# One-hot blocks that pick a set of seven table blocks, one GAT column of 28

## The chip, the cores and the metric

The kernel runs on one core of one Trainium2 chip. The metric is the device time of one execution in microseconds; a time is the median of several runs. The core has a matrix engine (TensorE, PE in the profile), a vector engine (VectorE, DVE), a scalar engine (ScalarE, ACT), a general engine that here issues the indirect DMAs (GpSimd, POOL), and a queue that issues plain DMAs (SyncE, SP).

## What is computed

A graph of 6,250 nodes and 100,000 edges, sorted by destination, goes through a chain of graph layers. After a first relational layer come five graph attention (GAT) layers, then one dot-product attention layer and three multi-head layers. The five GAT layers are those that the change touches:

```python
def _gat_layer(x, src, dst, W, a_src, a_dst, b, n):
    h = x @ W
    al = h @ a_src
    ar = h @ a_dst
    logit = jax.nn.leaky_relu(al[src] + ar[dst], SLOPE)
    alpha = _segment_softmax(logit, dst, n)
    out = jax.ops.segment_sum(alpha[:, None] * h[src], dst, num_segments=n)
    return out + b
...
for _ in range(4):
    x = _gat_layer(x, src, dst, W_std, a_src_std, a_dst_std, b_std, n)
    x = jax.nn.gelu(x, approximate=False)
xcat = jnp.concatenate([in_x, x], axis=1)
return _gat_layer(xcat, src, dst, W_skip, a_src_skip, a_dst_skip, b_skip, n)
```

For each edge the row of its source node, `h[src]` with `al[src]`, has to be fetched from a table of the nodes.

## The kernel before

**Tiling.** The edges lie on 128 partitions, 784 in a row on each (`KT`), worked off in 28 chunks (`CHUNKS`) of 28 columns (`K`). A column is 128 edges, one on each partition. The node table has 6,272 rows, seen as 49 blocks (`C`) of 128; for GAT a row is 66 numbers wide (`TW`), and the table is in SBUF as `g.proj` and in DRAM as `g.d_t66`. Each layer is a node stage (`nodes`, which makes the table) and an edge stage (`edges`), one behind the other.

**Two ways to fetch a column.** The first `KG` columns of a chunk are gathered by POOL, one indirect DMA for each column (`gather`, L788), 128 rows of 264 bytes, into `rows[:, b]` of two buffers. POOL goes on to the next chunk when the vector engine has read the buffer (`rows_used`, set by L1106) and has copied that chunk's indices (`idx_ready`, L1037). The last `X` = 3 columns (`COLS = {"gat": 3}`) don't go through DRAM. The table stays in SBUF as three bf16 parts whose sum is the fp32 value (`split`, made once for a layer by L827, L972, L830 and L976). PE spreads the keys of a column over all partitions (L892), the vector engine compares them with the numbers of the table's rows and so makes 49 one-hot blocks of 128 x 128 (`one_hots`, L1015), and PE multiplies each with its table block and adds them up (`columns`, L899, 49 matmuls of 198 wide for one column). ScalarE copies the lowest part out of PSUM (L868), and the vector engine adds the three parts into `rows` (L1128, L1129).

**Order.** A chunk on the vector engine is: wait for the gathered columns and for `cols_taken`, copy the indices of the chunk after next (L1037) and its keys (L1039), work out logits, running maxima and factors (L1070 to L1105), weigh the rows (L1106), scan them (L1122), take the one-hot columns of the next chunk (L1128, L1129), and make the one-hot blocks for the chunk after that (L1015). The order on each engine is written out by hand; semaphores tie them. The first chunk of a layer has all its columns gathered, since no one-hot column is ready for it, and the last two chunks make no new blocks (`more`). So in one GAT edge stage POOL issues 28 * 25 + 3 = 703 gathers, and the vector engine makes 27 * 3 = 81 one-hot comparisons. In the rows below, the tile names `wide` and `turned` are the two shared pieces of SBUF in which the tiles of a layer lie: `wide` has `hot`, `split` and the state, `turned` has `rows`; `banks` is PSUM, `d_t` the node table in DRAM, `d_b` the values of the destination nodes, and `d_e` the states that the edge stage writes.

Of the kernel before, what the change touches and what calls it, by code (L numbers as in the profile page):

```python
# [21 lines left out]
I32 = mybir.dt.int32  # L22
BF16 = mybir.dt.bfloat16
# [4 lines left out]
P = 128  # L28
# [3 lines left out]
K = 28  # L32
# [182 lines left out]
def prepare(nc, g, a, ph, banks, tiles, halves, b_rows):  # L215
# [19 lines left out]
    nonempty = ph.sbuf("nonempty", [P, C])  # L235
    sums = ph.sbuf("sums", [P, 4, C])
    bnd = ph.sbuf("bnd", [P, 8])
    gat_wT = ph.sbuf("gat_wT", [D, D + 2 * D])
    gat_a = ph.sbuf("gat_a", [D, 4])
    ps_hist, ps_cum, ps_tot, ps_w = (banks[:, i] for i in range(2, 6))  # L240
# [56 lines left out]
    def _(v):  # L297
# [60 lines left out]
        def table_row(out, ids, lo, lo_f, hi_f):  # L358
            link(nc.vector.tensor_scalar(lo, ids, P - 1, None, ALU.bitwise_and))
            link(nc.vector.tensor_tensor(hi_f, ids, lo, ALU.subtract))  # L360
            link(nc.vector.tensor_scalar(lo_f, lo, float(C), None, ALU.mult))
            link(nc.vector.scalar_tensor_tensor(out, hi_f, 1.0 / P, lo_f, ALU.mult, ALU.add))

        v.wait_ge(s["loaded"], 16 * LOADS)
        table_row(g.src[:, 0:KT], src_i[:], lo_i[:], lo_f[:], hi_f[:])
        link(nc.vector.memset(g.src[:, KT:], 0))
        table_row(g.dst0[:], dst_i[:, 1:2], lo_i[:, 0:1], lo_f[:, 0:1], hi_f[:, 0:1])
        link(nc.vector.scalar_tensor_tensor(g.key[:], typ_i[:], float(NP), g.src[:, 0:KT], ALU.mult, ALU.add))

# [253 lines left out]
NG = 7  # L623
GC = C // NG
GROUPS = [(j * GC, (j + 1) * GC) for j in range(NG)]
COLS = {"gat": 3}
HOTS = 2


def edge_tiles(kind, update=False, clear=None, **_):  # L630

    X = COLS.get(kind, 0)
    H = NH if kind == "multi" else 1
    R = D + 2 * H
    TW = {"gat": D + 2, "dot": 2 * D, "multi": 2 * D + DE if update else 2 * D}[kind]
    BW = {"gat": 1, "dot": D, "multi": D + DE if update else D}[kind]
    EW = DE if kind == "multi" else 1
    tiles = dict(b_rows=[P, K, BW], b_f=[P, 2, BW, K], values=[P, 2, R, K], state=[P, 2, K, R],
                 prod=[P, K, D if kind != "gat" else 1], e_rows=[P, 2, K, EW],
                 e_T=[P, K // 4 if kind == "multi" else 1, P], pre=[P, K, EW], sq=[P, K, EW],  # L640
                 zeros=[P, K if clear is not None else 1, 96])
    if X:
        tiles.update(hot=[P, HOTS, C, P // 2], split=[P, C, 3 * TW // 2])
    return dict(rows=[P, 2, K, TW]), tiles


def edges(nc, g, ph, banks, rows, tiles, ready, kind, a=None, update=False, clear=None):
# [37 lines left out]
    else:  # L685
# [5 lines left out]
    s = ph.signals("pool_steps sp_steps we_read state_init dve_link logits_done exps_done loaded e_turned e_copied "  # L691
                   "e_product we_product pre_ready gelu_done centred squared var_ready rooted tail_saved "
                   "b_loaded b_turned spread_done mask_ready factors_wide states_done states_turned zeros_set "
                   "split_hi split_rest split_mid split_done keys keys_turned hot_made cols_done low_copied cols_taken",
                   "idx_ready e_loaded gathered rows_used stored e_ready e_stored", "edge_")
    rows = rows["rows"]
    b_rows, b_f, values, state, prod, e_rows, e_T, pre, sq, zeros = (
# [11 lines left out]
    prime = ph.sbuf("prime", [1, 4])  # L709
    if X:  # L710
        key_f = ph.sbuf("key_f", [P, X])
        low = ph.sbuf("low", [P, X, TW])
        hot, split = tiles["hot"].bitcast(BF16), tiles["split"].bitcast(BF16)
        rest = flat(tiles["state"].rearrange("p b k r -> p (b k) r"))[:, 0:C * TW].rearrange("p (c w) -> p c w", w=TW)
        ps_key = banks[:, 0, 0:X * P].rearrange("p (x e) -> p x e", e=P)
        ps_col = banks[:, 1:1 + X, 0:3 * TW]
    ps_eT, ps_em, ps_we, ps_same, ps_w, ps_keep = (
        banks[:, 0], banks[:, 1:3], banks[:, 3], banks[:, 4], banks[:, 5], banks[:, 6:8])

    same_w = ps_same[:, 0:MR * K].rearrange("p (f k) -> p f k", k=K)  # L720
    weights = ps_w[:, 0:H * K].rearrange("p (h k) -> p h k", k=K)
# [81 lines left out]
    def _(act):  # L803
# [20 lines left out]
        if X:  # L824
            act.wait_ge(ready["result_copied"], ready["copied"])
            for c0, c1 in GROUPS:
                nc.scalar.copy(split[:, c0:c1, 0:TW], g.proj[:, c0:c1, 0:TW]).then_inc(s["split_hi"], 1)  # L827
            for j, (c0, c1) in enumerate(GROUPS):
                act.wait_ge(s["split_rest"], j + 1)
                nc.scalar.copy(split[:, c0:c1, TW:2 * TW], rest[:, c0:c1, :]).then_inc(s["split_mid"], 1)  # L830
        act.wait_ge(s["state_init"], 1)
        widen_mask(0)
        for b in range(2):
# [4 lines left out]
        def one(t, b, more):  # L838
# [24 lines left out]
            wide.then_inc(s["factors_wide"], 1)  # L863
            if update:
                turn_e(2 * chunk + 2)
            if X and (more or b == 0):
                act.wait_ge(s["cols_done"], X * (chunk + 1))
                nc.scalar.copy(low[:], ps_col[:, :, 2 * TW:]).then_inc(s["low_copied"], 1)  # L868

            act.wait_ge(s["spread_done"], (PARTS + 1) * (chunk + 1) + 1)  # L870
            turn_b(chunk + 2, b)

# [11 lines left out]

    @block.tensor
    def _(pe):
        def columns(n, nb):

            pe.wait_ge(s["keys"], n)
            pe.wait_ge(s["hot_made"], X * (n - 1) + 1)  # L890
            for i in range(X):
                mm = nc.tensor.matmul(ps_key[:, i, :], key_f[:, i:i + 1].to_broadcast([P, P]), g.ident[:],  # L892
                                      start=True, stop=True)
            mm.then_inc(s["keys_turned"], 1)
            pe.wait_ge(s["cols_taken"], n)
            for i in range(X):
                pe.wait_ge(s["hot_made"], X * (n - 1) + i + 2)
                for c in range(C):
                    mm = nc.tensor.matmul(ps_col[:, i, :], hot[:, (X * (nb + 1) + i) % HOTS, c, :], split[:, c, :],  # L899
                                          start=c == 0, stop=c == C - 1)  # L900
                mm.then_inc(s["cols_done"], 1)

        if X:
            pe.wait_ge(s["split_done"], len(GROUPS))
            columns(1, 1)
            with pe.Fori(0, LOOPS - 1) as t:
                for b in range(2):
                    columns(2 * t + b + 2, b)
        if not multi:
            return  # L910
        pe.wait_ge(s["loaded"], 16 * (3 if update else 1))
# [43 lines left out]
                if update:  # L955
                    old_product(chunk + 1, 1 - b, t + b)

    LINKS = {"gat": 6, "dot": 7, "multi": 13 if update else 6}[kind] + (1 if X else 0)

    @block.vector  # L960
    def _(v):
# [4 lines left out]
        if X:  # L966
            v.sem_inc(s["cols_taken"], 1)
            v.sem_inc(s["hot_made"], 1)
            nc.vector.tensor_copy(key_f[:], g.src[:, K + KG:2 * K]).then_inc(s["keys"], 1)
            for j, (c0, c1) in enumerate(GROUPS):  # L970
                v.wait_ge(s["split_hi"], j + 1)
                nc.vector.tensor_tensor(rest[:, c0:c1, :], g.proj[:, c0:c1, 0:TW], split[:, c0:c1, 0:TW],  # L972
                                        ALU.subtract).then_inc(s["split_rest"], 1)
            for j, (c0, c1) in enumerate(GROUPS):
                v.wait_ge(s["split_mid"], j + 1)
                nc.vector.tensor_tensor(split[:, c0:c1, 2 * TW:], rest[:, c0:c1, :], split[:, c0:c1, TW:2 * TW],  # L976
                                        ALU.subtract).then_inc(s["split_done"], 1)
        v.wait_ge(ready["spread_done"], 16 * C)
        v.wait_ge(ready["seeded"], 16)
# [25 lines left out]
            mask = ps_same[:, 0:PW * K]  # L1005
            nc.vector.tensor_tensor_scan(part, mask, part, 0.0, ALU.mult, ALU.add).then_inc(s["spread_done"], 1)  # L1006

        def one_hots(n, nb, first=False):

            v.wait_ge(s["keys_turned"], n)  # L1010
            for i in range(X):
                place = (X * (nb + 1) + i) % HOTS
                if not first or i >= HOTS:
                    v.wait_ge(s["cols_done"], X * (n - 1) + i + 1 - HOTS)
                nc.vector.tensor_tensor(hot[:, place], mid(ps_key[:, i, :], C), bc(g.row[:], P),  # L1015
                                        ALU.is_equal).then_inc(s["hot_made"], 1)

        for i in range(PARTS):
            spread_part(0, 0, 0, i, g.seed[:, seed0:seed0 + BW])
        if X:  # L1020
            one_hots(1, 1, True)

        def one(t, b, more):
            chunk = 2 * t + b
# [11 lines left out]

            nc.vector.tensor_copy(idx[:, b], g.src[:, bass.ds((chunk + 2) * K, K)]).then_inc(s["idx_ready"][b], 1)  # L1037
            if X and more:
                nc.vector.tensor_copy(key_f[:], g.src[:, bass.ds((chunk + 2) * K + KG, X)]).then_inc(s["keys"], 1)  # L1039
            if update:  # L1040

                e = e_rows[:, b]
# [81 lines left out]
            last.then_inc(s["states_done"], 1)  # L1124
            v.wait_ge(s["states_done"], chunk + 1)
            if X and (more or b == 0):
                v.wait_ge(s["low_copied"], chunk + 1)
                link(nc.vector.tensor_tensor(low[:], low[:], ps_col[:, :, TW:2 * TW], ALU.add))  # L1128
                nc.vector.tensor_tensor(rows[:, 1 - b, KG:K, :], low[:], ps_col[:, :, 0:TW],  # L1129
                                        ALU.add).then_inc(s["cols_taken"], 1)  # L1130
            if X and more:
                one_hots(chunk + 2, b)
            assert link.n == LINKS or not more, (kind, update, link.n)

        pairs(v, one)
# [401 lines left out]
def build(nc, a, out):  # L1537
    g = Graph()
    with ExitStack() as ctx:
        def sb(name, shape, dt=F32):  # L1540
            return ctx.enter_context(nc.sbuf_tensor(name, shape, dt))
# [9 lines left out]
        g.same, g.cut = sb("same", [P, KT + 2 * K]), sb("cut", [P, KT])  # L1551
        g.src = sb("src", [P, KT + 2 * K], I32)
        g.key = sb("key", [P, KT])
        g.attention = sb("attention", [P, 2, C])
        g.pass_cut = sb("pass_cut", [68, P])
        g.dst0, g.idx_join = sb("dst0", [P, 1], I32), sb("idx_join", [P, 1], I32)
# [112 lines left out]
```

## Time and profile before

| | us |
|---|---|
| median of 3 runs | 11793.48 |
| the runs | 11783.34, 11793.48, 11793.88 |
| the profiled execution | 11821.53 |
| its span, first to last instruction | 11819.8 |
| TensorE clock granted, mean | 0.618 of full speed |

The profile is of one execution, 28.05 us above the median; what it shows is summed against its own time. Busy time is the time in which an engine executes an instruction; for the indirect DMAs of POOL that is the time in which it makes the descriptors, and the time until the data has landed is not in it. The idle time in front of an instruction stands in square brackets with what ended it; "issue" says that the profile knows nothing that the engine waited for.

### The profile page before, as it was taken

What the parts mean: (1) busy time and instruction counts of PE and PEld (TensorE: products, weight loads), DVE (VectorE), ACT (ScalarE), POOL (GpSimd) and SP (SyncE); (2) the same over time, 40 slices, a digit from 0 to 9 for tenths busy, and PEclk for the clock granted to TensorE, in tenths of its full rate; (3) what the DMA queues carried; (4) which work ended last, traced back from release to release, by engine and by line L of the source; (5) the groups of instructions that cost most, each with busy time, mean ns of one, the idle gap of its engine ahead of it and who ended that gap; (6) DMA issues with size and microseconds to landing.
All of it is one profiled execution on the core that took longest, in us unless ns stands there. A gap on an engine that the chain in (4) does not pass through costs nothing. (4 is left out here: it accounts for less than half of the span.)

```text
span 11819.8 us, 97262 instructions
## 1 busy us (share of the span) xinstructions
PE 4147.6 (35%) x29516; PEld 3800.7 (32%) x29516; DVE 8321.7 (70%) x10164; ACT 3015.9 (26%) x3540; POOL 8795.2 (74%) x8439
## 2 busy tenths in 40 slices
PE   5343435553553455355345510002111322242222
PEld 5333424443553444345344410001111322232222
DVE  6333339995995999599689945554555588858887
ACT  1010111112112111211211122222232345535553
POOL 7888867777776777677677767776777677767775
PEclk7555557776776777677677755555555555555555
DMA  5333332221221222122133323332333344434442
GB/s 180 33 36 33 33 60 53 59 57 38 60 56 44 53 56 60 38 60 56 45 94 100 105 80 118 114 117 82 121 116 118 107 139 150 149 105 144 147 149 89
DMA packets 573927, 1019.95 MB, mean 86 GB/s; under 512 B 307908, under 2 KB 372392, under 8 KB 562600
## 3 DMA queue, kind: packets, MB, share of 16 engines
q0 software_dynamic: 382624, 403.21, 18.4%
q1 hardware_dynamic: 139398, 305.47, 7.5%
q10 hardware_dynamic: 51842, 310.55, 6.5%
q8 instruction: 25, 0.41, 0.0%
q14 instruction: 38, 0.31, 0.0%
HBM read 601.44 MB, written 430.03 MB: 87 GB/s over the span
## 5 line engine op out<-in xcount | busy, mean ns | idle before, releaser
L788 POOL DMA_INDIRECT turned<-d_t,idx x6651 | 6531.3, 982 | 2026.7 <-issue 2011.8
L899 PE MATMUL banks<-wide 128*128 128x198 bf16 x19845 | 2172.5, 279 | 2099.6 <-DVE wide L1015 2099.1
L899 PEld LDWEIGHTS banks<-wide 128*128 128x128 bf16 x19845 | 2015.0, 111 | 2252.3 <-DVE wide L1015 2003.9
L1015 DVE TENSOR_TENSOR wide<-banks,row 128x6272 bf16<-128x6272 f32 x405 | 2688.2, 6682 | 18.1 <-PE banks L899 16.8
L615 POOL DMA_INDIRECT d_acc<-work,idx x784 | 1239.9, 1582 | 251.2 <-issue 233.2
L875 ACT COPY wide<-wide 128x1848 f32<-128x1848 f32 (+1 forms) x252 | 924.3, 3668 | 1219.9 <-DVE wide L1122 1219.9
L919 PE MATMUL banks<-ident,wide 128*128 128x128 f32 x994 | 284.2, 434 | 2611.3 <-DVE wide L1067 1392.4
L919 PEld LDWEIGHTS banks<-ident,wide 128*128 128x128 f32 x994 | 188.5, 231 | 2684.4 <-ACT wide L808 1155.4
L1122 DVE TENSOR_TENSOR_SCAN wide<-banks,wide 128x224 f32<-128x224 f32 (+1 forms) x1008 | 1024.1, 1078 | 5.8
L857 ACT ACTIVATE banks<-factors 128x28 f32<-128x28 f32 (+1 forms) x252 | 55.7, 221 | 3620.8 <-DVE factors L1095 3620.8
L1037 DVE COPY idx<-src 128x28 int32 x252 | 51.2, 203 | 1305.5 <-DMA turned<-d_t,idx 1305.1
L1106 DVE TENSOR_TENSOR wide<-turned,banks 128x1792 f32<-128x1792 f32 x252 | 847.5, 3363 | 0.0
L1006 DVE TENSOR_TENSOR_SCAN wide<-banks,wide 128x448 f32<-128x448 f32 (+1 forms) x725 | 624.1, 901 | 41.2 <-ACT banks L812 32.9
L1506 POOL DMA_INDIRECT wide<-d_e,idx_last x441 | 429.1, 973 | 145.2 <-issue 131.7
L817 ACT COPY wide<-wide 128x28 f32<-128x28 f32 (+2 forms) x270 | 516.7, 1914 | 33.5 <-DMA wide<-d_b 33.4
L528 DVE CAST idx<-idx_f 128x28 int32<-128x28 f32 x28 | 5.3, 190 | 736.6 <-DMA d_acc<-work,idx 736.2
L544 PE MATMUL banks<-ident,key_f 128*128 128x128 f32 x1568 | 254.1, 338 | 662.5 <-DVE key_f L493 662.5
L1453 PE MATMUL banks<-ident,tail 128*65 128x128 f32 (+1 forms) x9 | 4.1, 461 | 1333.6 <-DVE wide L1234 1333.6
L544 PEld LDWEIGHTS banks<-ident,key_f 128*128 128x128 f32 x1568 | 245.2, 247 | 671.1 <-DVE key_f L493 667.3
L1453 PEld LDWEIGHTS banks<-ident,tail 128*65 128x65 f32 (+1 forms) x9 | 1.5, 167 | 1336.0 <-DVE wide L1234 1336.0
L1075 DVE TENSOR_TENSOR wide<-turned,wide 128x448 f32<-128x448 f32 x448 | 408.5, 974 | 0.0
L554 PE MATMUL banks<-b_f,hots 128*128 128x64 f32 x1568 | 341.4, 405 | 157.8 <-DVE b_f L509 90.9
(286 smaller groups left out, 7689.5 us busy)
## 6 DMA issues: line engine op xcount, KB each, us to landing
d_e<-wide ACTq DMA_DIRECT2D x168, 924.0 KB
turned<-d_t,idx POOLq DMA_INDIRECT x6651
d_e<-wide ACTq DMA_DIRECT2D x84, 1008.0 KB
wide<-d_b SPq DMA_DIRECT2D x60, 1344.0 KB
wide<-d_b SPq DMA_DIRECT2D x60, 896.0 KB, 4.6
wide<-d_edge SPq DMA_DIRECT2D x86, 448.0 KB, 6.5
d_b<-wide SPq DMA_DIRECT2D x28, 1344.0 KB, 4.8
d_b<-zeros ACTq DMA_DIRECT2D x1, 25088.0 KB, 75.3
```

The lines of the kernel that those rows point to most:

```text
L544: mm = nc.tensor.matmul(ps_key[i % 2][:, (k - k0) * P:(k - k0 + 1) * P], key_f[:, b, k:k + 1].to_broadcast([P, P]), g.ident[:], start=True ...
L615: gp.indirect_dma_start(g.d_acc[r][:, :], offset(idx[:, b, k:k + 1]), sums[:, b, k, :], None, compute_op=ALU.add).then_inc(added[b][r], 16)
L788: gp.indirect_dma_start(rows[:, b, k, :], None, table[:, :], offset(idx[:, b, k:k + 1])).then_inc(s["gathered"][b], 16)
L817: nc.scalar.copy(b_f[:, b], b_rows[:].rearrange("p k f -> p f k")).then_inc(s["b_turned"], 1)
L875: nc.scalar.copy(state[:, b], values[:, b].rearrange("p f k -> p k f")).then_inc(s["states_turned"], 1)
L899: mm = nc.tensor.matmul(ps_col[:, i, :], hot[:, (X * (nb + 1) + i) % HOTS, c, :], split[:, c, :], start=c == 0, stop=c == C - 1)
L919: mm = nc.tensor.transpose(ps_eT[:, (q - q0) * P:(q - q0 + 1) * P], e_columns(b, q), g.ident[:])
L1006: nc.vector.tensor_tensor_scan(part, mask, part, 0.0, ALU.mult, ALU.add).then_inc(s["spread_done"], 1)
L1015: nc.vector.tensor_tensor(hot[:, place], mid(ps_key[:, i, :], C), bc(g.row[:], P), ALU.is_equal).then_inc(s["hot_made"], 1)
L1106: nc.vector.tensor_tensor(V[:, 0:D, :].rearrange("p (h d) k -> p h d k", h=H), G[:, :, v0:v0 + D].rearrange("p k (h d) -> p h d k", h=H), ...
L1122: last = nc.vector.tensor_tensor_scan(flat(V[:, f0:f1, :]), flat(keep[:, m:m + f1 - f0, :]), flat(V[:, f0:f1, :]), 0.0, ALU.mult, ALU.add)
L1506: gp.indirect_dma_start(st[:, c, :], None, states[:, :], offset(g.idx_last[:, c:c + 1])).then_inc(s[f"collected{j}"], 16)
```

## The change

- One column of 28 instead of three is picked by one-hot blocks (`COLS = {"gat": 1}`), so POOL gathers 27 columns of a chunk and the first chunk's 28th.
- The 49 table blocks are seen as 7 sets (`SETS`) of 7 blocks (`SET`). A one-hot block names the set and the row in it, not the block: `one_hots` compares the keys with `first_rows`, 7 numbers in place of 49. Its output is 7 x 128 = 896 elements on each partition where there were 6,272.
- PE multiplies such a block with the 7 table blocks of the set side by side (7 x 66 = 462 wide), for each of 7 sets and each of the 3 bf16 parts: 21 matmuls of 462 wide for a column. All three parts add up in PSUM, so ScalarE's copy of the low part and the two additions go.
- In PSUM each edge then has 7 candidate rows. The vector engine makes a mask of 7 (`member`, from `g.iota` and `g.in_set`), multiplies (`found`), and sums over the 7 with a reduction into `rows`.
- The number of the block in its set (`g.in_set`) and the row to compare with (`g.set_row`) are worked out once in `prepare` for all chunks: two memsets and five small operations.
- `split` is laid out by part, so that the 7 blocks of a set lie side by side; `key_f` is copied from `g.set_row`.

```diff
@@ prepare @@
         table_row(g.src[:, 0:KT], src_i[:], lo_i[:], lo_f[:], hi_f[:])
         link(nc.vector.memset(g.src[:, KT:], 0))
+        link(nc.vector.memset(g.in_set[:], 0.0))
+        link(nc.vector.memset(g.set_row[:], 0.0))
+        columns = hi_f.rearrange("p (c k) -> p c k", k=K)[:, :, K - PICKED:]
+        link(nc.vector.tensor_scalar(set_i[:], columns, 37.0 / P, None, ALU.mult))
+        link(nc.vector.tensor_scalar(set_i[:], set_i[:], 8, None, ALU.logical_shift_right))
+        link(nc.vector.tensor_scalar(set_f[:], set_i[:], float(SET), None, ALU.mult))
+        link(nc.vector.scalar_tensor_tensor(g.in_set[:, 0:CHUNKS, :], columns, 1.0 / P, set_f[:],
+                                            ALU.mult, ALU.subtract))
+        link(nc.vector.tensor_tensor(g.set_row[:, 0:CHUNKS, :], set_f[:],
+                                     lo_f.rearrange("p (c k) -> p c k", k=K)[:, :, K - PICKED:], ALU.add))
...
-COLS = {"gat": 3}
-HOTS = 2
+COLS = {"gat": 1}
+PICKED = max(COLS.values())
+SETS = 7
+SET = C // SETS
+assert SETS * SET == C
...
-        tiles.update(hot=[P, HOTS, C, P // 2], split=[P, C, 3 * TW // 2])
+        tiles.update(hot=[P, X, SETS, P // 2], split=[P, 3, C, TW // 2], found=[P, X, SET, TW])
...
@@ edges: scalar @@
-            if X and (more or b == 0):
-                act.wait_ge(s["cols_done"], X * (chunk + 1))
-                nc.scalar.copy(low[:], ps_col[:, :, 2 * TW:]).then_inc(s["low_copied"], 1)
-
...
@@ edges: tensor, columns @@
-                for c in range(C):
-                    mm = nc.tensor.matmul(ps_col[:, i, :], hot[:, (X * (nb + 1) + i) % HOTS, c, :], split[:, c, :],
-                                          start=c == 0, stop=c == C - 1)
+                for j in range(SETS):
+                    for part in range(3):
+                        mm = nc.tensor.matmul(ps_col[:, i, :], hot[:, i, j, :],
+                                              flat(split[:, part, j * SET:(j + 1) * SET, :]),
+                                              start=j == 0 and part == 0, stop=j == SETS - 1 and part == 2)
...
@@ edges: vector, one_hots and the end of a chunk @@
-                place = (X * (nb + 1) + i) % HOTS
-                if not first or i >= HOTS:
-                    v.wait_ge(s["cols_done"], X * (n - 1) + i + 1 - HOTS)
-                nc.vector.tensor_tensor(hot[:, place], mid(ps_key[:, i, :], C), bc(g.row[:], P),
+                nc.vector.tensor_tensor(hot[:, i], mid(ps_key[:, i, :], SETS), bc(first_rows, P),
                                         ALU.is_equal).then_inc(s["hot_made"], 1)
...
-                v.wait_ge(s["low_copied"], chunk + 1)
-                link(nc.vector.tensor_tensor(low[:], low[:], ps_col[:, :, TW:2 * TW], ALU.add))
-                nc.vector.tensor_tensor(rows[:, 1 - b, KG:K, :], low[:], ps_col[:, :, 0:TW],
+                link(nc.vector.tensor_tensor(member[:], mid(g.iota[:, 0:SET], X), bc(g.in_set[:, chunk + 1, :], SET),
+                                             ALU.is_equal))
+                v.wait_ge(s["cols_done"], X * (chunk + 1))
+                link(nc.vector.tensor_tensor(found[:], ps_col.rearrange("p x (c w) -> p x c w", w=TW), bc(member[:], TW),
+                                             ALU.mult))
+                nc.vector.tensor_reduce(rows[:, 1 - b, KG:K, :], found.rearrange("p x c w -> p x w c"), AX.X,
                                         ALU.add).then_inc(s["cols_taken"], 1)
```

**On POOL**, at a GAT edge stage: the gathers of the first two chunks, then the body of the loop over pairs of chunks, which runs 13 times. Before:

```order
44 L1513 DMA d_b<-proj,idx_first 106624x1 x49
45 L1516 DMA seed<-d_t,dst 128x66
46 L779 UNCONDITIONAL_BRANCH
47 L788 DMA turned<-d_t,idx 128x66 x53
48 L794 UNCONDITIONAL_BRANCH
49 L794 ISA
50 L788 DMA turned<-d_t,idx 128x66 x50
```

and in the changed kernel, where `gather` is at L804:

```order
44 L1527 DMA d_b<-proj,idx_first 106624x1 x49
45 L1530 DMA seed<-d_t,dst 128x66
46 L795 UNCONDITIONAL_BRANCH
47 L804 DMA turned<-d_t,idx 128x66 x55
48 L810 UNCONDITIONAL_BRANCH
49 L810 ISA
50 L804 DMA turned<-d_t,idx 128x66 x54
```

Two more gathers stand ahead of the loop, and four more in each round of it; nothing else moved on POOL.

**On the vector engine**, at the end of the loop's first chunk and the start of its second. Before:

```order
298 L1122 SCALAR_TENSOR_TENSOR wide<-banks,wide 128x924
299 L1122 SCALAR_TENSOR_TENSOR wide<-banks,wide 128x896
300 L1128 TENSOR_TENSOR low<-low,banks 128x198
301 L54 REGISTER_ALU
302 L1129 TENSOR_TENSOR turned<-low,banks 128x198
303 L1014 ISA
304 L1015 TENSOR_TENSOR wide<-banks,row 128x6272 x2
305 L1014 REGISTER_ALU
306 L1015 TENSOR_TENSOR wide<-banks,row 128x6272
307 L1032 REGISTER_ALU
308 L1033 REGISTER_ALU
309 L1037 ISA
```

and in the changed kernel:

```order
305 L1133 SCALAR_TENSOR_TENSOR wide<-banks,wide 128x924
306 L1133 SCALAR_TENSOR_TENSOR wide<-banks,wide 128x896
307 L1138 ISA
308 L1138 TENSOR_TENSOR member<-iota,in_set 128x7
309 L54 REGISTER_ALU
310 L1141 TENSOR_TENSOR wide<-banks,member 128x462
311 L54 REGISTER_ALU
312 L1143 TENSOR_REDUCE turned<-wide 128x66
313 L1026 TENSOR_TENSOR wide<-banks,row 128x896
314 L1043 REGISTER_ALU
315 L1044 REGISTER_ALU
316 L1048 ISA
```

The three comparisons of 6,272 elements became one of 896, and the two additions became a mask, a product and a reduction; the scans ahead of them stay.

## Rows read from the trace of the kernel before

**Rows 1.** The page: busy time of each engine, and busy tenths in 40 slices.

```profile
PE 4147.6 (35%) x29516; PEld 3800.7 (32%) x29516; DVE 8321.7 (70%) x10164; ACT 3015.9 (26%) x3540; POOL 8795.2 (74%) x8439
...
DVE  6333339995995999599689945554555588858887
...
POOL 7888867777776777677677767776777677767775
```

**Rows 2.** The five GAT edge stages: busy us and instructions of each engine.

```profile
1777.00:2656.00 879.00, 453.08 (x4125) 422.58 (x4125) 825.29 (x653) 160.86 (x206) 663.49 (x703) 0.77 0.24 57
...
5922.00:6801.00 879.00, 454.10 (x4125) 423.28 (x4125) 827.85 (x656) 160.85 (x206) 663.27 (x703) 0.76 0.34 101
```

**Rows 3.** Groups in the first GAT edge stage: count, busy us, mean ns, idle before.

```profile
L788 POOL DMA_INDIRECT turned<-d_t,idx x703 | 663.5, 944 | 214.2 <-issue 214.2
L1015 DVE TENSOR_TENSOR wide<-banks,row 128x6272 bf16<-128x6272 f32 x81 | 537.7, 6683 | 3.7 <-PE banks L899 3.5
...
L1128 DVE TENSOR_TENSOR low<-low,banks 128x198 f32<-128x198 f32 x27 | 9.8, 362 | 0.9
```

**Rows 4.** POOL in order of time, first stage: first gather, the last ones, what follows.

```profile
1777.14 0.95 POOL L788 DMA_INDIRECT turned<-d_t,idx  x1 [0.31 <-issue]
...
2641.14 0.94 POOL L788 DMA_INDIRECT turned<-d_t,idx  x1 [0.30 <-issue]
...
2653.62 0.94 POOL L788 DMA_INDIRECT turned<-d_t,idx  x1 [0.31 <-issue]
2676.06 0.94 POOL L1499 DMA_INDIRECT edge_state<-d_e,idx_join  x1 [21.49 <-POOLq L139]
```

**Rows 5.** DVE in order of time, the last three chunks of that stage.

```profile
2596.84 0.28 DVE L1037 COPY idx<-src 128x28 int32 x1
...
2607.48 0.36 DVE L1128 TENSOR_TENSOR low<-low,banks 128x198 f32<-128x198 f32 x1
...
2608.15 19.88 DVE L1015 TENSOR_TENSOR wide<-banks,row 128x6272 bf16<-128x6272 f32 x3
2627.95 0.41 DVE L1037 COPY idx<-src 128x28 int32<-128x28 int32 x1
2628.03 0.33 DVE L1070 TENSOR_TENSOR logits<-turned,wide 128x28 f32<-128x28 f32 x1
...
2656.24 0.18 DVE L1037 COPY idx<-src 128x28 int32<-128x28 int32 x1 [17.05 <-DMA turned<-d_t,idx]
```

**Rows 6.** The longest PE burst for one column in those chunks, all engines by time.

```profile
2614.89 6.07 PE L899 MATMUL banks<-wide 128*128 128x198 bf16 x49 [11.18 <-DVE wide L1015]
```

**Rows 7.** One chunk of the dot stage, all engines in order of time.

```profile
7042.22 3.61 DVE L1075 TENSOR_TENSOR wide<-turned,wide 128x448 f32<-128x448 f32 x4
7043.17 1.73 POOL L788 DMA_INDIRECT turned<-d_t,idx  x1 [0.31 <-issue]
7045.20 1.47 POOL L788 DMA_INDIRECT turned<-d_t,idx  x1 [0.30 <-issue]
7045.87 2.02 DVE L1077 TENSOR_REDUCE logits<-wide 128x28 f32<-128x1792 f32 x1
7046.97 0.94 POOL L788 DMA_INDIRECT turned<-d_t,idx  x1 [0.30 <-issue]
```

**Rows 8.** Groups in the dot stage (6969 to 7985 us).

```profile
L788 POOL DMA_INDIRECT turned<-d_t,idx x784 | 776.8, 991 | 238.9 <-issue 238.9
```

**Rows 9.** The start: DVE in `prepare`, then POOL and ScalarE before the first accumulation.

```profile
101.74 0.10 DVE L366 MEMSET src<- 128x56 int32 x1
101.88 0.15 DVE L359 TENSOR_SCALAR work<-work 128x1 int32<-128x1 int32 x1
...
163.65 0.96 POOL L598 DMA_INDIRECT d_b<-x,idx_first  x1 [0.30 <-issue]
...
170.78 3.22 ACT L567 COPY b_f<-b_rows 128x1792 f32<-128x1792 f32 x1 [44.84 <-DMA b_rows<-d_b]
...
176.64 1.62 POOL L615 DMA_INDIRECT d_acc<-work,idx  x1 [12.04 <-ACT work L585]
```

More of the change, by code:

```diff
@@ L237, in prepare @@
     bnd = ph.sbuf("bnd", [P, 8])
+    set_i = ph.sbuf("set_i", [P, CHUNKS, PICKED], I32)
+    set_f = ph.sbuf("set_f", [P, CHUNKS, PICKED])
     gat_wT = ph.sbuf("gat_wT", [D, D + 2 * D])
@@ L693, in edges @@
                    "b_loaded b_turned spread_done mask_ready factors_wide states_done states_turned zeros_set "
-                   "split_hi split_rest split_mid split_done keys keys_turned hot_made cols_done low_copied cols_taken",
+                   "split_hi split_rest split_mid split_done keys keys_turned hot_made cols_done cols_taken",
                    "idx_ready e_loaded gathered rows_used stored e_ready e_stored", "edge_")
@@ L711, in edges @@
         key_f = ph.sbuf("key_f", [P, X])
-        low = ph.sbuf("low", [P, X, TW])
-        hot, split = tiles["hot"].bitcast(BF16), tiles["split"].bitcast(BF16)
+        member = ph.sbuf("member", [P, X, SET])
+        hot, split, found = tiles["hot"].bitcast(BF16), tiles["split"].bitcast(BF16), tiles["found"]
+        first_rows = g.row.rearrange("p (s c) -> p s c", c=SET)[:, :, 0]
         rest = flat(tiles["state"].rearrange("p b k r -> p (b k) r"))[:, 0:C * TW].rearrange("p (c w) -> p c w", w=TW)
         ps_key = banks[:, 0, 0:X * P].rearrange("p (x e) -> p x e", e=P)
-        ps_col = banks[:, 1:1 + X, 0:3 * TW]
+        ps_col = banks[:, 1:1 + X, 0:SET * TW]
     ps_eT, ps_em, ps_we, ps_same, ps_w, ps_keep = (
-        banks[:, 0], banks[:, 1:3], banks[:, 3], banks[:, 4], banks[:, 5], banks[:, 6:8])
+        banks[:, 0], banks[:, 1:3], banks[:, 3], banks[:, 5, 256:] if X else banks[:, 4], banks[:, 5], banks[:, 6:8])
     same_w = ps_same[:, 0:MR * K].rearrange("p (f k) -> p f k", k=K)
@@ L826, in _ @@
             for c0, c1 in GROUPS:
-                nc.scalar.copy(split[:, c0:c1, 0:TW], g.proj[:, c0:c1, 0:TW]).then_inc(s["split_hi"], 1)
+                nc.scalar.copy(split[:, 0, c0:c1, :], g.proj[:, c0:c1, 0:TW]).then_inc(s["split_hi"], 1)
             for j, (c0, c1) in enumerate(GROUPS):
                 act.wait_ge(s["split_rest"], j + 1)
-                nc.scalar.copy(split[:, c0:c1, TW:2 * TW], rest[:, c0:c1, :]).then_inc(s["split_mid"], 1)
+                nc.scalar.copy(split[:, 1, c0:c1, :], rest[:, c0:c1, :]).then_inc(s["split_mid"], 1)
         act.wait_ge(s["state_init"], 1)
@@ L886, in _, with columns @@
     def _(pe):
-        def columns(n, nb):
+        def columns(n):
             pe.wait_ge(s["keys"], n)
@@ L904, in _ @@
             pe.wait_ge(s["split_done"], len(GROUPS))
-            columns(1, 1)
+            columns(1)
             with pe.Fori(0, LOOPS - 1) as t:
                 for b in range(2):
-                    columns(2 * t + b + 2, b)
+                    columns(2 * t + b + 2)
         if not multi:
@@ L956, in _ @@
                     old_product(chunk + 1, 1 - b, t + b)
-    LINKS = {"gat": 6, "dot": 7, "multi": 13 if update else 6}[kind] + (1 if X else 0)
+    LINKS = {"gat": 6, "dot": 7, "multi": 13 if update else 6}[kind] + (2 if X else 0)
     @block.vector
@@ L968, in _ @@
             v.sem_inc(s["hot_made"], 1)
-            nc.vector.tensor_copy(key_f[:], g.src[:, K + KG:2 * K]).then_inc(s["keys"], 1)
+            nc.vector.tensor_copy(key_f[:], g.set_row[:, 1, :]).then_inc(s["keys"], 1)
             for j, (c0, c1) in enumerate(GROUPS):
                 v.wait_ge(s["split_hi"], j + 1)
-                nc.vector.tensor_tensor(rest[:, c0:c1, :], g.proj[:, c0:c1, 0:TW], split[:, c0:c1, 0:TW],
+                nc.vector.tensor_tensor(rest[:, c0:c1, :], g.proj[:, c0:c1, 0:TW], split[:, 0, c0:c1, :],
                                         ALU.subtract).then_inc(s["split_rest"], 1)
@@ L975, in _ @@
                 v.wait_ge(s["split_mid"], j + 1)
-                nc.vector.tensor_tensor(split[:, c0:c1, 2 * TW:], rest[:, c0:c1, :], split[:, c0:c1, TW:2 * TW],
+                nc.vector.tensor_tensor(split[:, 2, c0:c1, :], rest[:, c0:c1, :], split[:, 1, c0:c1, :],
                                         ALU.subtract).then_inc(s["split_done"], 1)
@@ L1006, in spread_part, with one_hots @@
             nc.vector.tensor_tensor_scan(part, mask, part, 0.0, ALU.mult, ALU.add).then_inc(s["spread_done"], 1)
-        def one_hots(n, nb, first=False):
+        def one_hots(n):
             v.wait_ge(s["keys_turned"], n)
             for i in range(X):
-                place = (X * (nb + 1) + i) % HOTS
-                if not first or i >= HOTS:
-                    v.wait_ge(s["cols_done"], X * (n - 1) + i + 1 - HOTS)
-                nc.vector.tensor_tensor(hot[:, place], mid(ps_key[:, i, :], C), bc(g.row[:], P),
+                nc.vector.tensor_tensor(hot[:, i], mid(ps_key[:, i, :], SETS), bc(first_rows, P),
                                         ALU.is_equal).then_inc(s["hot_made"], 1)
@@ L1020, in _ @@
         if X:
-            one_hots(1, 1, True)
+            one_hots(1)
         def one(t, b, more):
@@ L1038, in one @@
             if X and more:
-                nc.vector.tensor_copy(key_f[:], g.src[:, bass.ds((chunk + 2) * K + KG, X)]).then_inc(s["keys"], 1)
+                nc.vector.tensor_copy(key_f[:], g.set_row[:, chunk + 2, :]).then_inc(s["keys"], 1)
             if update:
@@ L1126, in one @@
             if X and (more or b == 0):
-                v.wait_ge(s["low_copied"], chunk + 1)
-                link(nc.vector.tensor_tensor(low[:], low[:], ps_col[:, :, TW:2 * TW], ALU.add))
-                nc.vector.tensor_tensor(rows[:, 1 - b, KG:K, :], low[:], ps_col[:, :, 0:TW],
+                link(nc.vector.tensor_tensor(member[:], mid(g.iota[:, 0:SET], X), bc(g.in_set[:, chunk + 1, :], SET),
[4 more added lines that the diff above has]
+                nc.vector.tensor_reduce(rows[:, 1 - b, KG:K, :], found.rearrange("p x c w -> p x w c"), AX.X,
                                         ALU.add).then_inc(s["cols_taken"], 1)
             if X and more:
-                one_hots(chunk + 2, b)
+                one_hots(chunk + 2)
             assert link.n == LINKS or not more, (kind, update, link.n)
@@ L1553, in build @@
         g.key = sb("key", [P, KT])
+        g.in_set, g.set_row = sb("in_set", [P, CHUNKS + 2, PICKED]), sb("set_row", [P, CHUNKS + 2, PICKED])
         g.attention = sb("attention", [P, 2, C])
```

## The prediction, made before the change was run

> **What bounds the kernel now.** I read the page first, for where the change lies. The one-hot comparison exists only in the five GAT edge stages. On the page [rows 1] two engines are busy for much of the span, DVE for 70% and POOL for 74%, and from the seventh slice to the twenty-third, in which those stages lie, DVE mostly shows 9 and POOL 7. By the page, then, DVE looks like the limit there and POOL looks a quarter idle. The change takes work from DVE and gives some to POOL, so everything hangs on whether this is so.
>
> Next come the stages by themselves [rows 2]. All five look alike; the first and the last stand for them. Of 879 us DVE is busy for 825 to 828 and POOL for 663, with 703 gathers in each. The groups of the first stage [rows 3] say what POOL's other time is: its 214.2 us of idle time are all "issue", 703 times 0.30 us, in front of each gather. So a gather occupies POOL's queue for 0.944 us of work and 0.30 us between, and it never waited for another engine in the whole stage. POOL in order of time [rows 4] says the same: the first gather starts at 1777.14 and the 703rd at 2653.62, so 876.48 us / 702 = 1.2486 us from one to the next. 25 of them take 31.21 us, and a DVE chunk [rows 5] takes 2627.95 - 2596.84 = 31.11 us: the two engines are almost exactly balanced, which is why DVE looks full.
>
> Which of two full engines sets the end is told by the end of the stage. The last chunk but one makes no one-hot blocks, so DVE is done early; then it stands idle for 17.05 us until 2656.24, released by a gather [rows 5]. POOL meanwhile starts gathers from 2641.14 to 2653.62, eleven of them, at (2653.62 - 2641.14) / 10 = 1.248 us [rows 4]. **POOL's row of gathers is what bounds the GAT edge stages.** That its pace is the same while DVE rests as while DVE is full also says that the 0.30 us is not something that DVE causes.
>
> **What the change removes.** On DVE, per chunk: three comparisons, 3 x 6.68 = 20.0 us [rows 3], and the two additions at L1128 and L1129, about 0.72 us. PE has two columns fewer. ScalarE loses a copy. None of it lies on POOL, so it is worth nothing while POOL is never held; its worth is only that DVE gets slack, of which the stage has no use.
>
> **What it adds on POOL.** The order of POOL shows 55 gathers in place of 53 ahead of the loop and 54 in place of 50 in each of 13 rounds: 55 + 13 x 54 = 757 gathers for 703, which is 54 more in a stage. At 1.2486 us each that is 67.4 us a stage, and **337.1 us for five stages**. Nothing hides it: POOL is the engine that is never waited out, and the stage cannot end before its last gather has landed. What stands behind the last gather is unchanged: landing (2653.62 + 0.94 to 2656.24, 1.7 us), the last chunk on DVE, the store and the join, after which POOL starts again at 2676.06 [rows 4].
>
> **What it adds elsewhere, and its cover.** DVE gets, per chunk, a comparison of 896 elements, by the 6.68 us for 6,272 about 0.95 us [rows 3]; a mask of 7 elements, which costs like the small logits sum, 0.33 us at most [rows 5]; a product of 462 elements with one operand in PSUM, by 0.362 us for 198 at most 0.84 us [rows 3]; and a reduction of 462, by 2.02 us for 1,792 about 0.52 us [rows 7]. That is some 2.7 us. What stays of a chunk runs from 2596.84 to 2607.48, 10.6 us [rows 5]. So DVE needs about 13.3 us of a chunk that now lasts 27 x 1.2486 = 33.7 us. To reach POOL it would have to be wrong by 20 us.
>
> PE: one column took at most 6.07 us in 49 matmuls of 198 [rows 6]. The new column is 21 of 462, and 21 x 462 = 49 x 198 = 9,702 columns streamed, so again about 6 us. It starts when the one-hot blocks are there, at about 14 us into a chunk, and is wanted only at about 11 us into the next one, some 30 us later. DVE's new wait for `cols_done` therefore finds it done; behind this wait stand the reduction, the next comparison and the next chunk, and POOL would feel it only through `rows_used`, which is set for one buffer while the other is being filled, a whole chunk ahead.
>
> The start: seven small operations in `prepare`, by 0.10 and 0.15 us for their neighbours and up to 0.2 us from one to the next about 1.5 us on DVE [rows 9]. They come after POOL's first scatter may start. POOL then works off its 49 scatters up to 163.65, ScalarE waits 44.84 us for a load behind them, and POOL's first accumulation waits for ScalarE [rows 9]. So I put them at nothing, and at 1.5 us if that cover were gone. The new layout of `split` changes neither the number nor the size of the operations that make it; nothing.
>
> **Could the pace of a gather change?** This is the one term that matters, 756 intervals in each of five stages. Above it: in the dot stage the mean gather takes 0.991 us in place of 0.944 [rows 8], because now and then one is held up. The chunk shown has one of 1.73 and one of 1.47 us [rows 7], and both lie beside L1075, a product of two tensors in SBUF; beside the reduction L1077 the gather takes 0.94 again. Of the new operations the mask has two inputs in SBUF; the product and the comparison read one from PSUM, as L1015 does, which fills most of the stage while the mean gather takes 0.944 us [rows 3]; the reduction has one input. If the mask held up a gather for its whole length in each of 135 chunks, that is at most 135 x 0.33 = 45 us; at 0.15 us, the length of the shortest rows in [rows 9], it is 20 us. I take 0, because the small sum at L1070 has two inputs in SBUF as well and the stage has no gather held up, and keep 20 us for the range. Below: nothing in the stage is faster than 1.248.
>
> The Trainium skill speaks of this in "SBUF — State Buffer", section "Who interferes with whom": a VectorE instruction with two SBUF inputs contends with a GpSimd instruction that reads SBUF, and a reduction never does. The trace agrees (1.73 us beside L1075, 0.94 beside L1077), and by that rule the mask alone could cost, and the sum would be 337 to 382 us.
>
> **The sum.** 11821.53 + 337.1 = 12158.6 us for the profiled execution. Against the median of the runs, 28.05 us lower, 11793.48 + 337.1 = **12130.6 us**, 2.9% slower.
>
> **Rivals.**
>
> *DVE was the clock, and the time falls.* The mechanism: DVE sits at 94% of each stage and paces POOL's gathers through the two buffers, or the 0.30 us in front of each goes away when DVE has slack. If the gap went wholly, the stage would take 756 x 0.944 = 714 us in place of 876, and the kernel 5 x 163 = 814 us less, 10,979 us. The point from which it decides is a pace of 876.5 / 756 = 1.159 us: below it the change is not slower. For it: DVE 9 and POOL 7 in the slices [rows 1]. Against it: the idle time before gathers is "issue" in full [rows 3], and 1.248 stays while DVE rests for 17 us [rows 4, 5]. 3%, with 1% more for a pace just at the break-even.
>
> The Trainium skill, "Perfetto Trace Analysis", section "Identifying the Most-Contended Engine", says to take the engine with the highest occupancy and to optimize this one first, which here is DVE and is this rival; the trace speaks against it, since POOL's occupancy leaves out the 0.30 us in front of each gather.
>
> *Gathers are held up as in the dot stage.* The new SBUF traffic of DVE costs what L1075 does. Each gather would cost 0.991 - 0.944 = 0.047 us more, 5 x 757 x 0.047 = 178 us on top: 12,309 us. For it: the mask and the small operations around it. Against it: in the dot stage the stall goes with 3.61 us of long two-input products [rows 7], and nothing of that length is added. 4%.
>
> *The change does not do what it says.* If POOL gathered as many columns as before, the time would stay. The order of POOL rules that out; under 1%.
>
> **How the numbers follow.** The forecast holds 92%, and its own spread is what the bounds make: down some 15 us for the spread of the runs (11783 to 11794) and a slightly faster pace, up 20 us for the mask, 1.5 us for the start and 10 us for the spread. The range 12,115 to 12,163 holds it, and the rivals together are less than 2 in 10, so it need not reach them. A measurement can tell about 0.2% from no change. Slower by more than that is the forecast with the dot-stage rival, 96%; within it 1%; faster 3%.
>
> **What would show each step.** 757 gathers in a stage and 3,785 in the five; 944 ns for a mean gather and 0.30 us before it; the first to the last gather of a stage 944 us in place of 876. DVE's busy time in a stage falls by over 400 us, and the vector engine waits for a gather in each chunk, for some 18 us (33.7 - 13.3, less what small gaps take). No wait for `cols_done` of more than the latency of a semaphore. Outside the GAT edge stages nothing moves. I would be wrong if the gathers came at another pace than 1.2486 us, or if DVE showed a new wait for PE ahead of the product that is passed on to `rows_used`.

## The result and the profile after

| | before | changed |
|---|---|---|
| median of 8 runs, us | 11793.68 | 12135.52 |
| lowest and highest | 11783.34 to 11797.00 | 12116.36 to 12146.51 |
| profiled execution, us | 11821.53 | 12134.94 |
| its span | 11819.8 | 12133.2 |

The changed kernel is slower: ratio 1.0291, 95% interval 1.0279 to 1.0302. The medians are 341.8 us apart; the forecast was 337.1 and 12130.6 us.

The page of the changed kernel, busy time and the two engines in question in 40 slices, to be read beside [rows 1]:

```profile
PE 2839.8 (23%) x11966; PEld 2088.8 (17%) x11966; DVE 5937.9 (49%) x10036; ACT 2979.6 (25%) x3405; POOL 9029.2 (74%) x8709
...
DVE  6333323333333333233333334554555488868888
...
POOL 7888867777776777677677767776777677767775
```

DVE lost 2,384 us of work, which is 29% of what it had, and the kernel got slower. POOL's line of slices looks as before: in the GAT stages an engine that shows 6 or 7 of 10 in each slice was the limit in both.

The first and the last GAT edge stage (columns as in [rows 2]), each from the first gather to the landing of the last, in the changed kernel:

```profile
1777.00:2723.00 946.00, 193.66 (x619) 81.99 (x619) 348.36 (x626) 153.50 (x179) 714.58 (x758) 0.59 0.24 55
...
6190.00:7136.00 946.00, 195.06 (x619) 82.27 (x619) 350.83 (x627) 153.54 (x179) 714.63 (x758) 0.59 0.33 95
```

A stage is 946 us in place of 879, DVE's busy time in it 348 in place of 825. Its groups, beside [rows 3]:

```profile
L804 POOL DMA_INDIRECT turned<-d_t,idx x757 | 714.3, 944 | 230.7 <-issue 230.7
L912 PE MATMUL banks<-wide 128*128 128x462 bf16 x567 | 173.0, 482 | 338.0 <-DVE wide L1026 338.0
...
L1026 DVE TENSOR_TENSOR wide<-banks,row 128x896 bf16<-128x896 f32 x27 | 29.2, 1083 | 0.0
L1143 DVE TENSOR_REDUCE turned<-wide 128x66 f32<-128x462 f32 x27 | 27.6, 1023 | 0.9
...
L1141 DVE TENSOR_TENSOR wide<-banks,member 128x462 f32<-128x462 f32 x27 | 17.3, 641 | 0.9
```

The first line is the whole result: 757 gathers in place of 703, each 944 ns as before, all idle time before them "issue". The last line has DVE's new wait for PE, 0.9 us in the whole stage. POOL in order of time has the first gather of the stage and the last, and what follows, as in [rows 4]:

```profile
1777.54 0.95 POOL L804 DMA_INDIRECT turned<-d_t,idx  x1 [0.30 <-issue]
...
2721.29 0.94 POOL L804 DMA_INDIRECT turned<-d_t,idx  x1 [0.30 <-issue]
2743.69 0.94 POOL L1513 DMA_INDIRECT edge_state<-d_e,idx_join  x1 [21.45 <-POOLq L139]
```

(2721.29 - 1777.54) / 756 = 1.2483 us from one gather to the next, and the part after the last gather is what it was. The table below has the stages of both profiled executions, each from the start of its first gather to the start of the first join DMA behind it.

| stage | before, us | changed, us | difference |
|---|---|---|---|
| five GAT edge stages, first gather of each to its join | | | 67.2, 67.5, 67.4, 67.4, 67.3 = 336.8 |
| everything ahead of the first GAT edge stage | 1777.14 | 1777.54 | +0.4 |
| dot edge stage | 1045.90 | 1038.58 | -7.3 |
| first multi-head edge stage | 1045.91 | 1044.75 | -1.2 |
| second | 1118.60 | 1116.75 | -1.9 |
| third | 1118.33 | 1106.73 | -11.6 |

The whole loss is in the GAT edge stages. The dot and multi-head stages are not touched by the change; they came out 22 us shorter in this one pair of profiled executions; the paragraph on the untouched stages, below, says where.

A chunk on DVE, in order of time, to be read beside [rows 5]:

```profile
2656.55 0.18 DVE L1048 COPY idx<-src 128x28 int32 x1 [19.96 <-DMA turned<-d_t,idx]
...
2667.22 0.17 DVE L1138 TENSOR_TENSOR member<-iota,in_set 128x7 f32<-128x7 f32 x1
2667.42 0.64 DVE L1141 TENSOR_TENSOR wide<-banks,member 128x462 f32<-128x462 f32 x1
2668.10 1.02 DVE L1143 TENSOR_REDUCE turned<-wide 128x66 f32<-128x462 f32 x1
2669.04 1.07 DVE L1026 TENSOR_TENSOR wide<-banks,row 128x896 bf16<-128x896 f32 x1
...
2670.17 6.83 PE L912 MATMUL banks<-wide 128*128 128x462 bf16 x21 [12.49 <-DVE wide L1026]
...
2690.06 0.25 DVE L1048 COPY idx<-src 128x28 int32<-128x28 int32 x1 [19.95 <-DMA turned<-d_t,idx]
```

DVE works 13.6 us and waits 19.95 us for a gather, in a chunk of 33.5 us.

### The profile page after: what moved, and what is told of

Same layout as the page of the kernel before. It is cut to its first block and busy times, and to the rows that moved or that the text cites. A ratio compares the mean times of both kernels' runs of the same rounds, so it can differ in the third digit from the quotient of the medians.

```text
span 12133.2 us, 61714 instructions
## 1 busy us (share of the span) xinstructions
PE 2839.8 (23%) x11966; PEld 2088.8 (17%) x11966; DVE 5937.9 (49%) x10036; ACT 2979.6 (25%) x3405; POOL 9029.2 (74%) x8709
## 5 line engine op out<-in xcount | busy, mean ns | idle before, releaser
L804 POOL DMA_INDIRECT turned<-d_t,idx x6921 | 6766.1, 978 | 2108.8 <-issue 2093.6
L912 PE MATMUL banks<-wide 128*128 128x462 bf16 x2835 | 864.0, 482 | 1788.9 <-DVE wide L1026 1788.9
L1117 DVE TENSOR_TENSOR wide<-turned,banks 128x1792 f32<-128x1792 f32 x252 | 843.7, 3348 | 0.0
L912 PEld LDWEIGHTS banks<-wide 128*128 128x128 bf16 x2835 | 344.4, 126 | 2287.1 <-DVE wide L1026 1676.1
L904 PE MATMUL banks<-ident,key_f 128*128 128x128 f32 x270 | 107.5, 501 | 1895.5 <-DVE key_f L1050 1849.9
L1086 DVE TENSOR_TENSOR wide<-turned,wide 128x448 f32<-128x448 f32 x448 | 408.2, 973 | 0.0
L556 PE MATMUL banks<-ident,key_f 128*128 128x128 f32 x1568 | 249.7, 333 | 667.1 <-DVE key_f L505 667.1
L904 PEld LDWEIGHTS banks<-ident,key_f 128*128 128x128 f32 x270 | 67.7, 312 | 1955.4 <-DVE key_f L1050 1908.8
L566 PEld LDWEIGHTS banks<-b_f,hots 128*128 128x128 f32 x1568 | 336.6, 332 | 160.5 <-issue 86.5
L556 PEld LDWEIGHTS banks<-ident,key_f 128*128 128x128 f32 x1568 | 240.4, 242 | 676.1 <-DVE key_f L505 671.9
```

What stands on the lines that cost most here:

```text
L556: mm = nc.tensor.matmul(ps_key[i % 2][:, (k - k0) * P:(k - k0 + 1) * P], key_f[:, b, k:k + 1].to_broadcast([P, P]), g.ident[:], start=True ...
L566: mm = nc.tensor.matmul(ps_sum[:, i, (k - k0) * D:(k - k0 + 1) * D], pairs[:, b, k, :], b_f[:, b, :, k], start=True, stop=True)
L804: gp.indirect_dma_start(rows[:, b, k, :], None, table[:, :], offset(idx[:, b, k:k + 1])).then_inc(s["gathered"][b], 16)
L912: mm = nc.tensor.matmul(ps_col[:, i, :], hot[:, i, j, :], flat(split[:, part, j * SET:(j + 1) * SET, :]), start=j == 0 and part == 0, stop ...
L1117: nc.vector.tensor_tensor(V[:, 0:D, :].rearrange("p (h d) k -> p h d k", h=H), G[:, :, v0:v0 + D].rearrange("p k (h d) -> p h d k", h=H), ...
```

## The experiments

Each is timed against the kernel before on the same chip; the first four shared a chip (kernel before 11805.89 us), the last two another (11788.17 us).

**Three columns the new way.** Only the new way of picking, with as many gathers as before.

```diff
 (the changed kernel)
-COLS = {"gat": 1}
+COLS = {"gat": 3}
```

> The new way of picking, but for three columns of 28 as before: 703 gathers in a GAT stage. Theory (only the number of gathers counts, 1.2485 us each): the time of the kernel before, 11794 us within 0.2%, though DVE's work in a chunk falls from 31.1 to about 19 us. Rival (DVE was the clock): faster than before, by up to 12 us in each of 135 chunks, 1,600 us.

Measured: 11806.43 us against 11805.89, ratio 1.0002 (0.9992 to 1.0012). Two groups of its first GAT edge stage:

```profile
L804 POOL DMA_INDIRECT turned<-d_t,idx x703 | 663.3, 944 | 214.2 <-issue 214.2
...
L1026 DVE TENSOR_TENSOR wide<-banks,row 128x896 bf16<-128x896 f32 x81 | 82.9, 1076 | 0.0
```

The 81 comparisons cost 82.9 us in place of 537.7 [rows 3], DVE is busy for 475 us of 878, and the time doesn't move. The rival, in which DVE was the clock, expected a gain of up to 1,600 us; it falls.

**One column the old way.** The other half of the change, the count alone.

```diff
 (the kernel before)
-COLS = {"gat": 3}
-HOTS = 2
+COLS = {"gat": 1}
+HOTS = 1
```

> The kernel before with one one-hot column of 28 instead of three (and one buffer for its 49 blocks), picked the old way: 757 gathers in a GAT stage. Theory: 11794 + 337 = 12131 us, the same as the changed kernel within 0.2%. Rival (the new way of picking itself costs or gains something): a difference from the changed kernel of over 0.3%, in either direction.

Measured: 12152.65 us, ratio 1.0294 (1.0277 to 1.0311), 346.8 us more than before on this chip. The ratio of the changed kernel was 1.0291. So the loss comes with the count of gathers, and the new way of picking adds or takes nothing that these intervals, 0.2% wide to either side, can show. Taken against the same chip's kernel before, it is 10 us more than the theory's 337; the gathers of its five stages came at 1.2482 to 1.2484 us, so those 10 us don't lie in the pace.

**Every column gathered.** What one-hot columns bring at all, and a third point for the line.

```diff
 (the kernel before)
-COLS = {"gat": 3}
+COLS = {"gat": 0}
```

> The kernel before with no one-hot columns: all 28 are gathered, 784 gathers in a GAT stage; the split of the table, the comparisons and PE's products are gone. Theory: 11794 + 81 x 5 x 1.2485 = 12299 us, on one line with 703 and 757 gathers. Rival (a part of the loss has to do with DVE or PE, not with the count): off that line by more than 30 us.

Measured: 12311.89 us, ratio 1.0431 (1.0414 to 1.0448), 506.0 us more than before; the theory gives 505.6. Its first stage has no one-hot work on DVE or PE, and the gather is the same:

```profile
L788 POOL DMA_INDIRECT turned<-d_t,idx x784 | 739.7, 944 | 238.9 <-issue 238.9
```

That is also the sharpest case against the idea that DVE's work slows a gather in these stages: the mean is 944 ns with 825 us of DVE work in a stage and with 269 us, none of it comparisons.

**Four columns the new way.** The change in the other direction: if a new column costs DVE about 3 us that it has to spare and saves POOL 1.25 us, then more of them.

```diff
 (the changed kernel)
-COLS = {"gat": 1}
+COLS = {"gat": 4}
```

> The new way of picking for four columns of 28: 676 gathers in a GAT stage, 24 in a chunk (30.0 us). DVE needs 10.6 + 4 x 2.75 = 21.6 us of it. Theory: 11794 - 27 x 5 x 1.2485 = 11625 us. Rival (PE becomes the bound): a new column took 21 x 0.385 = 8.1 us on PE in the changed kernel at the lower clock, four take 32.3 us and with the turn of the keys some 34 us a chunk, and the time would be about 11625 + 135 x 4 = 12165 us; at the higher clock four take some 17 us and the theory stands.

Measured: **11636.18 us, ratio 0.9859 (0.9843 to 0.9876)**, 169.7 us faster than before; the theory gives 168.5. PE did not become the bound. The window of its first stage and its groups:

```profile
1775.00:2620.00 845.00, 530.88 (x2476) 261.83 (x2476) 539.16 (x707) 153.75 (x179) 638.03 (x677) 0.80 0.25 58
```

```profile
L804 POOL DMA_INDIRECT turned<-d_t,idx x676 | 637.8, 943 | 206.0 <-issue 206.0
L912 PE MATMUL banks<-wide 128*128 128x462 bf16 x2268 | 506.5, 390 | 283.6 <-DVE wide L1026 283.6
```

and one chunk of it in order of time:

```profile
2488.81 18.30 PE L912 MATMUL banks<-wide 128*128 128x462 bf16 x84 [11.20 <-DVE wide L1026]
...
2500.84 0.18 DVE L1048 COPY idx<-src 128x28 int32 x1 [9.08 <-DMA turned<-d_t,idx]
```

84 matmuls took 18.3 us where 0.385 us for each, the spacing at the lower clock in the changed kernel, would have made it 32.3; the granted clock of the stage is 0.80, against 0.59 in the changed kernel. DVE still waits 9 us of a 30 us chunk for gathers. This kernel is 1.4% faster than the one before. The old way could not have gone there: DVE had no room for another comparison of 6.68 us in a chunk, as the last experiment shows. A fifth column was not run; it would need a PSUM bank that this layout does not have (of eight, one holds the keys and is full with four columns, one holds each column, and the other three are in use).

**More work for DVE in the changed kernel.** 13.4 us more in each chunk, whose output nothing reads. One operand lies in PSUM, as in the comparisons of the kernel before.

```diff
 (the changed kernel, one_hots; ballast is a tile of its own)
+            for j in range(2):
+                nc.vector.tensor_tensor(ballast[:, j], mid(ps_key[:, 0, :], C), bc(g.row[:], P), ALU.is_equal)
```

> The changed kernel with two more comparisons of 6,272 elements in each chunk that is followed by a one-hot column, whose output nothing reads: DVE's chunk grows from about 13.5 to 26.9 us of the 33.7 that POOL's gathers take. Theory (POOL bounds, DVE has 20 us of slack): the time of the changed kernel, 12135 us within 0.2%, and the mean gather at 944 ns. Rival (DVE's long operations slow POOL or lengthen the chunk): up to 135 x 13.4 = 1,800 us more.

Measured: 12120.14 us, ratio 1.0282 (1.0265 to 1.0299). Its stage holds the added work in full, and POOL did not notice:

```profile
L805 POOL DMA_INDIRECT turned<-d_t,idx x757 | 714.4, 944 | 230.7 <-issue 230.7
L1027 DVE TENSOR_TENSOR wide<-banks,row 128x6272 bf16<-128x6272 f32 x54 | 358.5, 6681 | 0.0
```

359 us of DVE work in each of five stages costs nothing. DVE's wait for a gather shrank from 19.96 to 6.82 us instead:

```profile
2655.92 0.18 DVE L1051 COPY idx<-src 128x28 int32 x1 [6.82 <-DMA turned<-d_t,idx]
```

**More work for DVE in the kernel before.** 6.7 us more in each chunk.

```diff
 (the kernel before, one_hots)
+                if i == 0:
+                    nc.vector.tensor_tensor(hot[:, place], mid(ps_key[:, i, :], C), bc(g.row[:], P),
+                                            ALU.is_equal).then_inc(s["ballast"], 1)
+                    v.wait_ge(s["ballast"], n)
```

> The kernel before with one more comparison of 6,272 elements in each such chunk, done twice to the same place: DVE's chunk grows from 31.1 to 37.9 us against 31.2 us of gathers. Theory (the two engines were balanced to about 0.1 us, with POOL setting the end): DVE now sets the pace, a chunk takes 37.9 us, and the kernel 135 x 6.7 = 900 us more than before, 12695 us, less some 3 us a stage. Rival (DVE had slack before): clearly less than 900 us.

Measured, in one round: 12582.51 us, ratio 1.0673 (1.0652 to 1.0694), 794 us more. The direction is as expected. The size is 106 us short of 900, and some 90 short with the 3 us a stage that I allowed for slack, so I mis-sized the slack. The first line of the groups of its first stage, and DVE at the end of that stage:

```profile
L788 POOL DMA_INDIRECT turned<-d_t,idx x702 | 662.4, 944 | 360.5 <-issue 209.8 <-DVE wide L1110 150.7
```

```profile
2761.88 0.17 DVE L1041 COPY idx<-src 128x28 int32 x1
...
2773.13 6.68 DVE L1016 TENSOR_TENSOR wide<-banks,row 128x6272 bf16<-128x6272 f32 x1
2779.85 19.89 DVE L1019 TENSOR_TENSOR wide<-banks,row 128x6272 bf16<-128x6272 f32 x3
2799.65 0.17 DVE L1041 COPY idx<-src 128x28 int32<-128x28 int32 x1
2810.85 0.18 DVE L1041 COPY idx<-src 128x28 int32<-128x28 int32 x1
```

Here POOL does wait for DVE, 150.7 us in a stage, as it never did before: this is what a stage looks like in which DVE is the clock, with chunks of 37.77 us. The added work is 27 x 6.68 = 180.4 us a stage; from the first gather of a stage to that of the next it grew by 158.9 us (1194.77 for 1035.88), and 5 x 158.9 = 794.5 us is the measured loss. What is missing, 21.5 us a stage, is slack at the two ends, to within a microsecond or two: DVE's wait of 17.05 us for the last chunk [rows 5] is gone, and of the 9.27 us that it waited near the start of the stage, in the kernel before, 3.55 us are left here:

```profile
1813.49 0.18 DVE L1037 COPY idx<-src 128x28 int32 x1 [9.27 <-DMA turned<-d_t,idx]
```

```profile
1812.63 0.25 DVE L1041 COPY idx<-src 128x28 int32 x1 [3.55 <-DMA turned<-d_t,idx]
```

I had counted the balance chunk by chunk and put the two ends at 3 us.

## Why the prediction was right, by its steps

*What bounds the stages.* Right, and for the reason given. The kernels with 676, 703, 757 and 784 gathers in a stage lie on one line, to within 10 us, on one chip: from 676 to 784 it is 675.7 us for 5 x 108 = 540 gathers, 1.251 us each, against 1.2486 us predicted. The line holds whether DVE is busy for 269, 462, 475, 539 or 825 us of a stage; it ends where DVE's chunk gets longer than POOL's, as in the last experiment. The reading that carried it was the end of the stage, where DVE stood idle and POOL went on at the same pace. The busy shares alone named either engine: POOL over the whole span (74% to 70%), DVE in the GAT stages (94% to 75%).

*The count.* 54 more gathers in a stage, as the order of POOL showed: x757. The term of 67.4 us a stage measured 67.2 to 67.5.

*The pace.* 1.2483 us in place of 1.2486, and no gather of the five stages over 1.0 us. The 20 us kept for the mask were not needed: at 2667.22 the mask ran beside a gather of 0.94 us, and none of the 3,785 gathers shows a hold-up. Neither rival of the pace happened. The prediction had a reason for that, which the traces bear out further than its two gathers: in the dot stage of the kernel before 47 of 784 gathers take over 1.0 us, every one of them beside L1075, the long product of two tensors in SBUF, and none of the 707 that run clear of it does. The GAT stages have no such product; their longest product, L1117 with one operand in PSUM, runs for 3.46 us at 2659.05 beside gathers of 0.94.

*DVE.* Sum right, parts not. Predicted 2.7 us for the new column, measured 0.17 + 0.64 + 1.02 + 1.08 = 2.9. The reduction was sized at 0.52 us from one of 1,792 elements in 2.02 us and took 1.02, about twice; the product was sized at 0.84 at most and took 0.64; the comparison 1.08 for 0.95. A chunk took 13.6 us for 13.3 predicted, and the wait for a gather 19.95 for "some 18".

*PE.* "About 6 us" was 6.83. The first 14 or so of the 21 matmuls came 0.385 us apart, which is 462 columns at 1.2 GHz, and the rest about twice as fast; the profile grants 0.59 in the stage where it was 0.77 [rows 2], and PE now works in one short burst a chunk, after 12.49 us of waiting. It cost nothing: the burst ends at 2677.00 and the product is wanted at 2700.65, some 24 us later.

*The start.* The seven operations moved the first GAT edge stage by 0.4 us, and POOL's first accumulation came 0.8 us earlier than before, not later. That fits the forecast of nothing, but can't tell it from the 1.5 us of the operations: over all kept traces the first GAT edge stage starts at 1774.1 to 1777.1 us in four kernels without the seven operations and at 1775.5 to 1779.0 us in four with them.

*The untouched stages.* "Outside the GAT edge stages nothing moves" did not hold for the one pair of profiles: the dot and multi-head stages were 22 us shorter after the change. The profiled execution before lay 28 us above the median and the one after 0.6 us below, so the spans differ by 313 us and the medians by 341.8. In the dot stage the traces show where the time is. From the first to the last gather it took 1014.5 us before and 1007.1 after, 7.4 us less, and the number of gathers of over 1.0 us is about the same, 47 and 48, all beside the same product (L1075, now L1086). Summed over the gathers beside it, what they take above the usual 0.94 us fell from 37.2 to 29.7 us, which is the whole 7.4. The group of [rows 8] after the change:

```profile
L804 POOL DMA_INDIRECT turned<-d_t,idx x784 | 769.4, 981 | 238.9 <-issue 238.9
```

*What stays open.* Why the same product holds the gathers up for longer in one execution than in another is not shown. These stages differ from trace to trace: the third multi-head stage takes 1057.7 us from the first to the last gather in the kernel with four columns, 1067.6 in the kernel before and 1070.3 with one column the old way, and no code there differs. For the same reason a difference of 5 us between the measured 341.8 and the forecast 337.1 says nothing; that the two are so close is in part luck. What the 0.30 us in front of each gather is made of is not shown either, only that it stays the same under every load of DVE that was run.

## What to carry to other kernels

Where two engines both look full, look at the end of the stage: the one that still works at the same pace while the other stands idle is the clock, whatever their busy shares say. Here the engine that issues indirect DMAs showed about three quarters busy at its limit (0.94 of 1.25 us); count what lies in front of each as part of it, and price a change by the number of DMAs it adds or takes. Then ask how much room the other engine has: before the change it was 0.1 us a chunk and some 22 us at the two ends of a stage, and 6.7 us more work a chunk cost 794 us. A cheaper way to do hidden work is worth nothing by itself, but it is worth what it allows you to move off the clock: here one column of 28 the cheap way lost 2.9%, four won 1.4%.

## What the runs showed of the hardware that I had not expected

A long product with both operands in SBUF holds up the indirect DMAs that run beside it, and nothing else on DVE does in the dot stage: all 47 gathers of over 1.0 us lie beside it. In the GAT stages, whose long operations on DVE all have an operand in PSUM, the mean gather stayed at 944 ns even with 825 us of DVE work.

A reduction over the strided axis (66 sums of 7, 462 elements read) takes 1.02 us, 2.2 ns an element; with four columns, 1,848 elements, it is 3.60 us, 1.95 ns an element, where the contiguous one of [rows 7], 28 sums of 64, takes 1.13. Whether the stride or the shortness of the sums makes the difference, no run separates. The product of the same 462 elements from PSUM takes 0.64 us. PE's granted clock in the first stage was 0.59, 0.71 and 0.80 with one, three and four columns the new way, where PE was busy for 194, 419 and 531 us of it; a column's 21 matmuls took 6.83 us alone and 18.3 / 4 = 4.6 us as one of four.
